# Layer 2 of a four-layer graph network: the 49 products of a strip in two blocks instead of seven

## What was changed

The 49 products of the strip before no longer run as seven blocks of seven, one after each of the units 1 to 7, but as a block of 24 after unit 2 and a block of 25 after unit 5. The two waits ahead of the first block move with it from unit 1 to unit 2. Units, scatters and their order are the same, and no engine but TensorE has other instructions.

```diff
                         for q, b, i, c in quarters(pe):
                             for k in range(8):
                                 make_unit(q, k)
-                                if k >= 1 and not (isinstance(q, int) and q == 0):
-                                    if k == 1:
+                                if k in (2, 5) and not (isinstance(q, int) and q == 0):
+                                    if k == 2:
                                         pe.wait_ge(w_kept, q * 8 + 2)
                                         pe.wait_ge(quarter_added, q)
-                                    sum_quarter(1 - b, NH * (k - 1) // 7, NH * k // 7)
+                                    sum_quarter(1 - b, 0 if k == 2 else NH // 2, NH // 2 if k == 2 else NH)
                                 if k in GROUPS_AFTER:
                                     n = PER * c + GROUPS_AFTER.index(k)
                                     sum_gathered(PER * 2 * i + n, n % 2, PER * i + n // 2)
```

## The program it belongs to

```python
def _gcn_conv(x, edge_index, edge_weight, W, b):
    ...
    norm = dis[row] * ew * dis[col]
    h = x @ W.T
    msg = norm[:, None] * h[row]
    out = jax.ops.segment_sum(msg, col, num_segments=n)
    return out + b
h = _gcn_conv(x, edge_index, edge_attr, W, b)
return jax.nn.relu(h)
```

## The kernel as it stood

| | us |
|---|---|
| median of 3 runs (lowest to highest) | 4623.02 (4621.28 to 4625.6) |
| the profiled execution | 4624.19 |
| its span in the trace | 4622.4 |
| of it the strips of layer 2, first to last product of line 924 | 1412.6 to 2361.2 |
| busy over the span: TensorE, VectorE, ScalarE, GpSimd | 3105.5, 2028.9, 1209.0, 2554.7 |
| busy in the 184 us from 1798 to 1982: TensorE, VectorE, ScalarE, GpSimd | 152.69, 133.42, 36.24, 142.06 |
| granted TensorE clock in these 184 us, as a share of full speed | 0.87 |

### Its profile

One profiled execution on the slowest core, in us unless ns is written; L12 is line 12 of the kernel. 1 busy time (PEld: TensorE's weight loads), 2 busy tenths in 40 slices (PEclk: granted clock), 3 DMA queues, 4 the chain that ended last, 5 costly groups with the idle time before them and its releaser, 6 DMA issues.

```text
span 4622.4 us, 84807 instructions
## 1 busy us (share of the span) xinstructions
PE 3105.5 (67%) x30072; PEld 2559.0 (55%) x30072; DVE 2028.9 (44%) x3694; ACT 1209.0 (26%) x1410; POOL 2554.7 (55%) x2548
## 2 busy tenths in 40 slices
PE   2348888769927788887875656656666666666666
PEld 1337777634527777777764444444444444444446
DVE  6988888420177767667752111111111111111115
ACT  0016666200011112111222222222222222222222
POOL 5100000230037777777757777777777777777771
PEclk6559999669958889888865555555555555555555
DMA  2114333247501111111122111111111111111120
GB/s 99 46 25 176 152 148 162 76 179 313 243 17 25 25 24 24 25 24 24 25 39 53 40 40 41 41 41 40 40 41 41 41 40 40 41 41 41 40 38 14
DMA packets 215861, 303.81 MB, mean 66 GB/s; under 512 B 139572, under 2 KB 168710, under 8 KB 209094
## 3 DMA queue, kind: packets, MB, share of 16 engines
q1 hardware_dynamic: 139048, 219.03, 13.3%
q0 software_dynamic: 76640, 82.73, 9.3%
HBM read 203.63 MB, written 97.94 MB: 65 GB/s over the span
## 4 chain that ended last, share of the span: by engine, by line
POOL 45%; issue 28%; PE 17%; DVE 6%; DMA 2%; POOLq 1%; ACT 0%; DVEq 0%; SPq 0%; ACTq 0%
POOL msg L674 42%; PE psum L872 3%; PE psum L895 3%; PE psum L897 3%; PE psum L859 3%; PE psum L857 3%; DVE oh_lo L1227 2%; DVE oh_hi L1347 1%; POOL ell_bf L657 1%; POOL c L711 1%; PE psum L924 1%; PE psum L1041 0%; DMA msg<-table,idx 0%; DMA front<-in_x_t 0%; DMA strips<-adj 0%
## 5 line engine op out<-in xcount | busy, mean ns | idle before, releaser
L674 POOL DMA_INDIRECT msg<-table,idx x2320 | 2294.9, 989 | 749.2 <-issue 738.4
L839 PE MATMUL psum<-onehot,act_in 128*64 128x38 f32 x3232 | 382.6, 304 | 469.9 <-ACT act_in L1127 469.9
L711 POOL TENSOR_TENSOR c<-c,minus_half 128x5 f32<-128x5 f32 (+1 forms) x70 | 89.2, 1288 | 1092.9 <-DVE c L1550 586.1
L839 PEld LDWEIGHTS psum<-onehot,act_in 128*64 128x64 f32 x3232 | 353.1, 220 | 500.7 <-ACT act_in L1127 500.7
L1464 DVE TENSOR_TENSOR act_in<-psum,msg 128x512 f32<-128x512 f32 x202 | 139.7, 692 | 1087.3 <-DMA msg<-table,idx 1087.3
L960 PE MATMUL psum<-ident,onehot 128*38 128x128 bf16 x1616 | 204.5, 307 | 338.6 <-DVE onehot L1459 338.6
L845 PE MATMUL psum<-Wt,edge_sb 128*128 128x256 f32 x808 | 419.3, 674 | 0.0
L1124 ACT ACTIVATE onehot_t<-psum 38x1024 bf16<-38x1024 bf16 x202 | 205.4, 1017 | 809.8 <-PE psum L960 809.8
L1102 ACT ACTIVATE strips_out<-psum 128x784 bf16<-128x784 f32 x400 | 325.8, 823 | 217.7 <-PE psum L872 216.2
L917 PE MATMUL psum<-w_hi,w_lo 128*128 128x98 bf16 x5568 | 330.7, 221 | 45.8 <-DVE w_hi L1385 30.9
L960 PEld LDWEIGHTS psum<-ident,onehot 128*38 128x38 bf16 x1616 | 157.5, 142 | 362.3 <-issue 362.3
(11 more groups left out here) (211 smaller groups left out, 4817.8 us busy)
## 6 DMA issues: line engine op xcount, KB each, us to landing
adj<-strips_out SPq DMA_DIRECT2D x25, 3136.0 KB, 9.5
strips<-adj SPq DMA_DIRECT2D x25, 3136.0 KB, 16.8
msg<-table,idx POOLq DMA_INDIRECT x2320
edge_sb<-in_edge_t SPq DMA_DIRECT2D x202, 128.0 KB, 2.1
table<-tab SPq DMA_DIRECT2D x30, 160.0 KB, 2.0
idx<-in_src_cols SPq DMA_DIRECT2D x290, 4.0 KB
q_win<-q_parts_dram SPq DMA_DIRECT2D x202, 14.2 KB
q_parts_dram<-xparts SPq DMA_DIRECT2D x10, 240.0 KB, 2.4
```

The source lines that it names most:

```text
L674: pool.indirect_dma_start(out=buf[:, t, 0:D], out_offset=None, in_=rows_of, in_offset=bass.IndirectOffsetOnAxis(ap=at[:, t:t + 1], axis=0))\
L839: last = mm(to[b][0:m, :], src[:, t, 0:m], onehot[:, b, t, :], start=t == 0, stop=t == TG - 1)
```

## Timing with the edit

The edit hardly moved the run time (-0.21%).

The changed kernel takes 4613.74 us (median of 16 runs, 4611.01 to 4615.89) where the kernel before takes 4623.17 us beside it (16 runs, 4621.03 to 4625.61): 9.4 us less, a ratio of 0.9979 with a 95% interval of 0.9971 to 0.9987. The profiled execution took 4615.7 us, its span is 4613.8 us (4622.4 before).

The account below looks back on a forecast made before the run. GpSimd's indirect DMAs were taken to bound layer 2's strips, about 990 us for 29 strips. With no term on the path that sets the end, the sum was zero: 4623 us, within 4613 to 4635 us.

Parts of the forecast that it names:

- GpSimd sets the pace and TensorE's order is off the path: Layer 2 strips: 655 of GpSimd's 663 indirect DMAs waited for nothing; moving products on TensorE adds no work, changes nothing.
- TensorE's work between two scatters: Layer 2 strips: 10.1 us before, becoming 10.85 us with 24 products and 11.1 us with 25, under GpSimd's 11.4 us.
- The 11.4 us: GpSimd's time for a group of eight indirect DMAs in layer 2, each 0.32 us issue plus a median 1.107 us.
- the short third one: TensorE's third stretch between scatters, a scatter and two units, shrinking to 3.6 us and giving back lateness of earlier blocks.
- The slack that hides a late scatter: Layer 2 strips: after data landing, index loading and the scatter, 5.6 us remain before GpSimd would stand still.
- The way to slower: TensorE runs the whole first stretch at the slow clock, 17.5 us, 0.5 us over the slack: about 4640 us; slower 0.15.
- On the path that sets the end I find no term: the sum is zero: Whole kernel: the change removes and adds no work on the path setting the end, so it gains 0 us.

## Afterwards

### Why the prediction was right and its sum was not

The forecast was no change, 4623 us within 4613 to 4635 us. The measured 4613.74 us lies inside by 0.74 us. The ratio 0.9979 is a small gain just past 0.2%, which had been given one chance in ten; its interval, 0.9971 to 0.9987, leaves open on which side of 0.2% it lies. That the time fell inside the range is luck: what moved it stood in no term of the sum.

**GpSimd sets the pace and TensorE's order is off the path: right.** GpSimd's idle time around its 704 indirect DMAs was 232.2 us before and 230.9 us after, nearly all of it issue, although TensorE's waits for VectorE's factors rose from 30.9 to 107.5 us. TensorE's work between two scatters was forecast as 10.85 and 11.1 us, under the 11.4 us that GpSimd needs for a group of eight DMAs. The 11.4 us went by the median DMA; groups really started 11.21 us apart before and 11.10 us after. The timeline after shows two scatters 11.13 us apart (1929.46 and 1940.59 us) with a wait of 0.91 us for VectorE inside, so the long stretches have no room left and the short third one makes up for them. (The working also gives all three stretches of the kernel before three units and three blocks; the third has two units and one block, 5.35 us. A whole strip has 25.55 us of work in both kernels, so nothing hangs on it.)

**The slack that hides a late scatter: right, but thinner than forecast.** The forecast had 5.6 us between the arrival of the next indices and the moment at which GpSimd would stand still. These are pieces of the chain after the change that ended last, within 1500 to 1800 us, in order of time (start, duration, what):

```profile
1548.13 2.60 DMA msg<-table,idx
1550.96 1.90 PE psum L839 x16
1552.86 2.08 PE psum L917 x24
1554.93 6.34 PE psum L924 x48
1561.27 1.21 PE psum L917 x24
...
1563.81 1.50 DVE w_hi L1385 x3
...
1565.54 1.25 PE psum L917 x24
1566.79 5.60 PE psum L924 x50
1572.39 2.31 PE psum L917 x48
1574.70 1.07 PE psum L839 x16
1575.93 1.66 DMA idx<-in_src_cols
1577.87 1.25 POOL msg L674
```

The block of 24 products takes 6.34 us where a block of 25 takes 5.60 us: TensorE's granted clock was 0.50 of full speed (its level of 1.2 GHz) ahead of it, where TensorE had waited 2.37 us for the gathered rows, 0.69 on average over its first 3.07 us and 1.00 behind them. Here the slack was used up. The indices landed at 1577.59 us, when GpSimd had just ended the DMA before, and GpSimd started 0.30 us later, as it does ahead of every DMA; so nothing was lost. The way to slower, a whole stretch at the slow clock that makes GpSimd stand still, did not happen. (Its sum is also slightly off: 28 times 0.5 us are 14 us, which gives 4637 and not 4640 us.) With the blocks moved to units 1 and 4, a block right ahead of a scatter, GpSimd did wait for indices twice, 2.50 and 2.61 us, so the slack isn't endless.

**"On the path that sets the end I find no term: the sum is zero": this is the step that failed.** It priced an indirect DMA as a fixed 1.107 us. It is not fixed: alone it takes 0.944 us, beside VectorE's instructions up to 1.46 us. The change left the number and the work of these DMAs as they were and shortened them by 9.1 us in all (765.1 to 756.0 us), beside a measured gain of 9.4 us. That VectorE's work stretches them was shown by taking two of three multiplications per weight factor from VectorE: without any change of GpSimd's waits its DMAs took 730.7 us, and the kernel 26.5 us less time.

**The main cause of the gain is when GpSimd's DMAs and VectorE's multiplications fall on each other, not the number of blocks.** Moving the products changed when VectorE makes its units. It did not change how often a DMA meets a multiplication (450 of 674 before, 454 of 680 after, overlapping for 292 and 296 us); a DMA that meets one took 1.128 us on average in place of 1.144 us. That the moment of a meeting decides is concluded from these counts; no run varied the moment alone. With two blocks of the same size after units 3 and 6 the DMAs took 764.8 us and no clear gain was left (4623.71 beside 4625.47 us). With the blocks after units 1 and 4 there was none either (4625.77 us). And a reorder of VectorE's short instructions alone, with the seven blocks kept, gave 6.0 us without any change on TensorE. Why the places after units 2 and 5 fall well isn't settled: the runs show that the lengths move with such orders, not a rule by which one could have been chosen ahead.

### What to carry to other kernels

An engine that never waits can still be slowed by its neighbour: look at the spread of the durations of the instruction that sets the pace (here 940 to 1461 ns for the same work), not only at its idle time, and see what runs beside the long ones. Don't stop at how much the two overlap: here the overlap stayed the same and the cost of it changed. Before a small gain is put down to the idea of a change, run the same idea in another place; here the same two blocks one unit later or earlier brought no gain clear of the noise. The lever that is worth something is the neighbour's work itself: about a third less of its load per unit brought 26 us, where shifting it about brought under 10.

### What the runs showed of the hardware

An indirect DMA issued by GpSimd takes 0.944 us where VectorE rests, also beside TensorE's matmuls. Where it meets VectorE's bf16 multiplications (line 1385) it takes 1.144 us on average and up to 1.46 us, with 0.30 us of issue ahead of it in both cases. The bf16 comparisons of the same units stretch it little (0.966 us). The same overlap can cost different amounts: 292 and 296 us of overlap with the multiplications went with means of 1.144 and 1.128 us, and in the unchanged layer 3 the same number of meetings with VectorE's comparisons (215) went with 0.968 us in the kernel before and 1.027 us with VectorE's work in layer 2 cut. Which moment of a DMA is the costly one stays open.
